# Graph attention, aggregation stage: distances of two heads at a time instead of four

### What does this kernel compute?

```
def _L1_gnn_ref(x, adj, kernels, attn_self, attn_neigh, biases):
    mask = (adj > 0).astype(x.dtype)
    for h in range(kernels.shape[0]):
        feats = x @ kernels[h]
        a_s = feats @ attn_self[h]
        a_n = feats @ attn_neigh[h]
        diff = a_s[:, None] - a_n[None, :]
        dense = jnp.exp(-(diff * diff)) * mask
        dense = dense / (dense.sum(axis=1, keepdims=True) + EPS)
        outs.append(dense @ feats + biases[h])
    return jax.nn.relu(jnp.concatenate(outs, axis=-1))
# before it: x = x + attention layer; h = relu(layernorm(x)); after it: x = x + result
```

### Which lines change?

The distances of a step are issued as two pairs. Each pair waits only for the Exp that read its own PSUM tensor in the step before. The first pair stands where all four stood; the second stands between the feature matmuls of the two pairs of heads. Each Exp waits for its own pair only.

```diff
-                act.wait_ge(dist_ready, g + 1)
                 for i in range(PAIRS):
+                    act.wait_ge(dist_ready, PAIRS * g + i + 1)
                     act.activation(w[:, slot, 2 * i:2 * i + 2, :], psD[i][:, :].rearrange("p (a m) -> p a m", a=2),
                                    ACT.Exp, scale=res["neg_unit"][:, :]).then_inc(exped, 1)
...
-            def distances(g):
+            def distances(g, i):
 
                 chunk, group, k = at(g)
                 if g:
-                    pe.wait_ge(exped, PAIRS * g)
-                for a in range(GH):
+                    pe.wait_ge(exped, PAIRS * (g - 1) + i + 1)
+                for a in (2 * i, 2 * i + 1):
                     rows = slice(32 * a, 32 * a + ROWS_USED)
...
                 for pair in range(PAIRS):
+                    if pair and g + LEAD < STEPS:
+                        distances(g + LEAD, pair)
                     if k == 0 and q:
...
             for g in range(LEAD):
-                distances(g)
+                for i in range(PAIRS):
+                    distances(g, i)
             for g in range(STEPS):
                 if g + LEAD < STEPS:
-                    distances(g + LEAD)
+                    distances(g + LEAD, 0)
```

### What does the profiler show before the change?

The page is one execution under the profiler, slowest core; times in us unless marked ns, Lnnn a source line. Parts: engine busy times, 40 slices in busy tenths (PEclk is TensorE's granted clock), DMA queues, the critical chain, the costliest instruction groups (busy, mean ns, idle before and its releaser), DMA issues. The chain is left out here.

```text
span 3552.7 us, 47623 instructions
## 1 busy us (share of the span) xinstructions
PE 3280.2 (92%) x17548; PEld 1288.2 (36%) x17548; DVE 2162.2 (61%) x2812; ACT 1558.9 (44%) x1705; POOL 568.1 (16%) x694
## 2 busy tenths in 40 slices
PE   5888999999999999999786699999999999999998
PEld 2443555555455554554333222222222222222222
DVE  5883332222322322322277888888898888888887
ACT  2332111111111111111133677777777777777775
POOL 1220000000000000000034222222222222222222
PEclk8998999999999999999899899999999999999999
DMA  2222222222122222221111689999999999999987
GB/s 80 74 71 93 62 65 65 65 65 62 62 65 65 65 65 61 63 65 56 39 50 33 155 204 209 210 216 212 216 218 205 214 210 213 215 210 210 218 206 163
DMA packets 180803, 452.45 MB, mean 127 GB/s; under 512 B 17024, under 2 KB 17024, under 8 KB 180672
## 3 DMA queue, kind: packets, MB, share of 16 engines
q0 software_dynamic: 75856, 218.40, 30.6%
q1 hardware_dynamic: 104816, 232.29, 21.0%
HBM read 249.30 MB, written 25.17 MB: 77 GB/s over the span
## 5 line engine op out<-in xcount | busy, mean ns | idle before, releaser
L997 ACT ACTIVATE w_w<-w_psD,neg_unit 128x1024 f32<-128x1024 f32 x1024 | 1085.2, 1111 | 414.4 <-PE w_psD L1102 318.7
L1023 DVE SCALAR_TENSOR_TENSOR w_w<-w_adj,w_w 128x2048 f32<-128x2048 f32 x512 | 1159.3, 2285 | 82.5 <-ACT w_w L997 77.8
L1116 PE MATMUL w_psO<-w_w,feats 128*64 128x512 f32 x4096 | 993.0, 606 | 0.0
L589 PE MATMUL a_psS<-hT_hi,a_gT 128*128 128x512 f16 x2048 | 653.0, 381 | 10.5 <-DMA a_gT<-g_dram 10.5
L623 ACT ACTIVATE a_pT_hi<-a_psT 128x512 f16<-128x512 f32 x256 | 153.0, 598 | 1035.5 <-PE a_psT L580 1035.5
L968 POOL DMA_DIRECT2D w_partial<-w_w x416 | 356.7, 858 | 952.4 <-DMA w_partial<-w_w 755.8
L656 DVE CUSTOM_DVE_ANT_0 a_scores<-a_psS,a_adj,a_row_scale 128x512 f32<-128x512 f32 x256 | 192.3, 751 | 354.6 <-PE a_psS L589 341.7
L670 DVE SCALAR_TENSOR_TENSOR a_mean<-a_psU,a_recip,v_unit 128x512 f32<-128x512 f32 x32 | 24.0, 750 | 627.5 <-issue 607.8
L1116 PEld LDWEIGHTS w_psO<-w_w,feats 128*64 128x64 f32 x4096 | 248.8, 136 | 398.3 <-issue 386.1
L589 PE MATMUL a_psS<-hT_lo,a_gT 128*128 128x512 f16 x1024 | 389.9, 381 | 0.0
L600 PE MATMUL a_psU<-v_hi,a_pT_lo 128*128 128x512 f16 x1024 | 388.1, 379 | 0.0
(11 more groups left out here) (172 smaller groups left out, 2259.5 us busy)
## 6 DMA issues: line engine op xcount, KB each, us to landing
w_adj<-adjT SPq DMA_DIRECT2D x256, 512.0 KB, 5.2
w_partial<-w_w POOLq DMA_DIRECT2D x224, 512.0 KB, 5.6
a_adj<-adj SPq DMA_DIRECT2D x128, 512.0 KB, 3.6
w_partial<-w_w POOLq DMA_DIRECT2D x224, 256.0 KB, 5.8
q_xin<-x SPq DMA_DIRECT2D x32, 256.0 KB, 2.7
g_dram<-q_gT POOLq DMA_DIRECT2D x32, 256.0 KB, 2.3
a_gT<-g_dram SPq DMA_DIRECT2D x32, 256.0 KB, 3.7
a_x_in<-x POOLq DMA_DIRECT2D x32, 256.0 KB, 3.0
```

The costliest lines, as they stand in the source:

```text
L589: mm = pe.matmul(psS[c % 2][:, :], gT[:, b.parity, g, t * P:(t + 1) * P], res[hT][:, t, c * TPC:(c + 1) * TPC, :], start=(i == 0), stop=(i ...
L997: act.activation(w[:, slot, 2 * i:2 * i + 2, :], psD[i][:, :].rearrange("p (a m) -> p a m", a=2), ACT.Exp, scale=res["neg_unit"][:, :]).th ...
L1023: dve.scalar_tensor_tensor(out=w[:, slot, :, :], in0=adj[:, pair % AS, g % 2, :].unsqueeze(1).broadcast_to([P, GH, MC]), scalar=0.0, in1=w ...
L1116: mm = pe.matmul(psO[pair][F * i:F * i + F, :], feats[:, k, F * head:F * head + F], w[:, slot, 2 * pair + i, :], start=(k == 0), stop=(k = ...
```

### How long did it take before?

| quantity | before |
|---|---|
| time, median of 3 | 3554.19 us (3554.13 to 3557.15) |
| the profiled execution's own time | 3554.3 us |
| span of its profile | 3552.7 us |
| TensorE busy over the span | 3280.2 us (92%) |
| VectorE busy | 2162.2 us (61%) |
| ScalarE busy | 1558.9 us (44%) |
| distances, first and last start | 1983.2 and 3524.1 us |
| one Exp, 128 by 1024 | 1.11 us, 1024 times |

### Faster or slower?

Slower: a run takes 4.0% more time than it did.

The changed kernel takes 3698.34 us (median of 4, 3696.95 to 3698.76), the kernel before in the same comparison 3555.02 us: a ratio of 1.0402, interval 1.0384 to 1.0420. It is 143 us slower.

The account below looks back on a forecast made before the run. The prediction took TensorE to bound the aggregation: 169 to 236 us added by the second pass and broken accumulation, 87 removed with the waits, so 82 to 149 us slower; 3668 us forecast, range 3620 to 3710.

Parts of the forecast that it names:

- TensorE sets the pace there: In the aggregation stage TensorE sets the pace, busy 189.66 of 200 us at the full granted clock.
- Two matmuls at a time take as long as four: Distance matmuls on TensorE: four side by side take 0.39 to 0.40 us, two as long, so a second pass is added.
- The price of the second pass: On TensorE in the aggregation steps: the second pass plus the broken feature accumulation add 169 to 236 us.
- The first term: Second pass on TensorE: 0.33 us from start of distances to start of features, 169 us over 512 steps.
- The break in the feature accumulation: Between the feature matmuls of the two pairs: estimated another 0.13 us a step, 67 us.
- The waits that go: TensorE's waits for the Exp ahead of the distances: the change can remove about 87 us and hardly more.
- The other side: Second pass hides in switches between feature matmuls at no cost; only waits go, about 3467 us; faster given 5%.

### Why was the prediction right?

**The main cause.** The kernel is 143 us slower because the change gives TensorE a second pass of distances in 509 of 512 steps, between the features of the two pairs of heads, at 0.47 us a step by the starts of its instructions. With the second pass left out and the split waits kept, the kernel took 3459.7 us; by the ratios to the kernel before, that is 239 us less than the changed kernel, and 509 times 0.47 is 239. It is also 96 us less than the kernel before: so much the removed waits give back, and 239 less 96 is the 143. With the second pair put back behind the first, so that four matmuls run side by side again wherever both Exps are done, the kernel took 3551.0 us, against 3558.1 for the kernel before on the same chip: that one place in the program is the whole loss.

**TensorE sets the pace there.** Right. It was busy 189.66 of 200 us before and 200.00 after, at a granted clock of 1.00 in both. Without the second pass it was still busy for all 200 us, and the time fell by what was taken off it.

**Two matmuls at a time take as long as four.** Right. Each takes 386 ns in both kernels, a group 0.39 us with two and 0.40 with four, and the features start 0.32 to 0.33 us after the distances either way; the busy time of the distances went from 202.5 to 398.4 us. The Trainium skill's page "TensorE: Matmul & The Clock Gate", section "The mechanism", says that a weight load for a tile in another group of rows is pulled ahead of running matmuls, so that such tiles overlap. The trace agrees: four matmuls in four different groups of rows took 0.40 us, four in only two groups took 0.60.

**The price of the second pass, 0.33 to 0.46 us a step.** Right at its upper end: 0.47. The first term, 0.33 us from the distances to the features, measured 0.32. The break in the feature accumulation, estimated at 0.13 us, measured 0.15: 1.01 us from a pair's features to the next distances against 0.86 unbroken. But the likeliest time, 3668 us, stood in the middle of the sum's range and so held only about half of the break, 32 us, where it cost 76. Less the 6 us by which the first term came out lower and the 9 by which the removed waits gave back more, that is 29 of the 30 us between the likeliest time and the measured one. The 1.08 us that the estimate took for one pair alone came from a row that the end of the shown stretch cuts after four of its eight matmuls: whole, they take 1.94 us, and no pair stood alone there. The pairs that do stand alone in the changed kernel took the same 1.08, so the figure held by luck.

What the 0.47 us are made of was not in the prediction. With both pairs at the start of the step and on the same two groups of rows, the features started 0.53 us after the first distances instead of 0.32, so a second pass that follows the first directly costs 0.21 us. (That kernel took 3583.7 us in all, since there most of the pass takes the place of a wait.) The other 0.26 come with the two more switches between distances and features. Over 509 steps that is 107 us for the lost side-by-side work and 132 for switching.

**The waits that go, 87 us and hardly more.** A little low: 96 us. The rows give a wait of 0.44 us in a step, counted from the modelled end of the features; by the starts such a step shrank from 2.71 to 2.19 us when the waits went.

**The other side, that the second pass hides and the time is about 3467 us.** The size was right, the condition didn't hold: 3459.7 us is what the kernel takes without the second pass, and no part of the pass was hidden in the changed kernel.

**What a switch is.** With all four distances between the two pairs of features, the kernel took 3616.4 us. Two steps, one with row sums and one without, took 6.03 us there in place of 5.90, with one switch more, though the break in the accumulation was there in every step. So the number of changes between kinds of matmul counts, not the break as such. The rest of that kernel's loss is the turn-back, the transposes of a finished part in 60 of the steps: they filled a wait before and cost 0.47 us each in that order. The distances use 32-row tiles of the array, the features 64-column tiles, the row sums 32-column tiles. The Trainium skill's page "TensorEngine Tiling (Array Packing)", section "Key Properties", says: "Changing tiling mode (not just tile) drains the TensorE". The trace agrees as far as it goes: 0.11 us from distances to features (0.32 less the 0.21 of a pass) and 0.15 from features to distances, and none between pairs of features. A satisfied wait for another engine is not the cause, since the feature matmuls of two steps ran on across one as a group of 1.94 us, as long as two pairs take without a wait. Whether the time is the draining of the array or a weight load that can't run ahead was not tried and stays open: the loads of the distances start at most 0.01 us before their matmuls, which fits both.

### What carries over to other kernels?

Count passes and switches on TensorE, not matmuls. Here the small matmuls that share the array in different groups of rows cost one pass together (0.40 us for four, 0.39 for two). Taking them apart cost a further pass (0.21 us) and, where other work lay between, two switches (0.26 us). Before loosening a wait on the bottleneck engine, compare what it costs, by starts of instructions and over all steps (here 96 us), with what the new order adds to that engine (here 239 us). Ask also what already hides in a wait: the turn-backs did in the kernel before, and with all four distances between the pairs of features they came to light as 28 us.

### What was not expected of the hardware?

The two switches between kinds of tiled matmul, 0.13 us each on average, cost more in this change than the pass itself: 0.26 us a step, against 0.21 for the second pass of 512 columns in two groups of rows. And with one pair left out the transfer engines, which were busy 0.94 of the time in a stretch of the aggregation before, went to 0.97 there and still did not hold TensorE up.
